# Every second group of value matmuls half a key tile earlier in an attention of 2,048 tokens

## The edit

`weigh` is called at every odd tile in both kernels, for the same two tiles of exponentials. At tiles 3, 7, 11 and 15 the call moves from behind both heads' pairs to between the pair of head 0 and that of head 1; at tiles 1, 5, 9 and 13 it stays. Three and five pairs thus stand between groups in turn, where four stood before.

```diff
@@ -1382,6 +1382,10 @@
                             if m % 32 == 0:
                                 pe.wait_ge(s["ring_out"], qmax_slot(u + 2) + 1)
                             max_scores(m)
+                        if k % 4 == 3 and h == 0:
+                            v, kp = divmod(u * (TILES // 2) + (k - LAG) // 2, TILES // 2)
+                            if v >= 0:
+                                weigh(v, kp)
                     if k == 2 and u >= 1:
                         dsum(u - 1)
                     if k == 5 and u >= 1 and u % PAIRS == 0:
@@ -1393,7 +1397,7 @@
                         qsel(u + 2, ring(qmax_slot(u + 2)), True).then_inc(s["qsel_done"], 1)
                     if k == 13 and u + 1 < UNITS:
                         with_max(u + 1)
-                    if k % 2 == 1:
+                    if k % 4 == 1:
                         v, kp = divmod(u * (TILES // 2) + (k - LAG) // 2, TILES // 2)
                         if v >= 0:
                             weigh(v, kp)
```

## The program it belongs to

```python
q = (x @ Wq + bq).reshape(b, s, H, HD)
k = (x @ Wk + bk).reshape(b, s, H, HD)
v = (x @ Wv + bv).reshape(b, s, H, HD)
scores = jnp.einsum('bqhd,bkhd->bhqk', q, k) / jnp.sqrt(jnp.float32(HD))
attn = jax.nn.softmax(scores, axis=-1)
o = jnp.einsum('bhqk,bkhd->bqhd', attn, v).reshape(b, s, d) @ Wo + bo
```

## Baseline

| | before |
|---|---|
| median of 3 runs | 1020.71 us |
| profiled execution | 1020.56 us, span 1018.7 us |
| TensorE busy | 770.5 us (76%) |
| VectorE busy | 703.4 us (69%) |
| ScalarE busy | 458.2 us (45%) |
| chain that ended last, by engine | TensorE 55%, VectorE 21%, ScalarE 9%, GpSimd 8% |
| chain, line of `weigh` (L1328) | 13% |
| chain, line of `scores` (L1315) | 11% |

### Its profile

How to read it: one execution, slowest core, us unless ns; L and a number is a source line. 1 busy time by engine, 2 the same in 40 slices (tenths; PEclk the granted TensorE clock), 3 DMA queues, 4 the chain that set the end, 5 groups by cost and what they waited for, 6 DMA issues and landing times.

```text
span 1018.7 us, 13666 instructions
## 1 busy us (share of the span) xinstructions
PE 770.5 (76%) x4771; PEld 421.2 (41%) x4771; DVE 703.4 (69%) x2243; ACT 458.2 (45%) x889; POOL 189.7 (19%) x169
## 2 busy tenths in 40 slices
PE   0627868899999999999999864692552786878997
PEld 0223334433333334333433253692351565454443
DVE  4899346788888887888788023342679999833565
ACT  0404233377777777777777720471220232514000
POOL 7892130000000000000000005005413123504000
PEclk9867967699999999999999965696665665958999
DMA  3508600400000000000000001211000000010000
GB/s 106 213 6 33 32 1 0 166 1 1 1 1 1 1 1 1 1 2 1 1 1 1 1 1 36 75 38 45 11 2 0 2 2 1 0 42 0 11 11 21
DMA packets 16724, 22.14 MB, mean 22 GB/s; under 512 B 2561, under 2 KB 14097, under 8 KB 15761
## 3 DMA queue, kind: packets, MB, share of 16 engines
q1 hardware_dynamic: 15120, 18.13, 8.4%
q0 software_dynamic: 1536, 3.15, 1.1%
HBM read 17.67 MB, written 5.11 MB: 22 GB/s over the span
## 4 chain that ended last, share of the span: by engine, by line
PE 55%; DVE 21%; ACT 9%; POOL 8%; issue 5%; DMA 2%; ACTq 0%; SPq 0%; DVEq 0%; POOLq 0%
PE banks L1328 13%; PE banks L1315 11%; PE banks L1655 6%; ACT s_probs L567 4%; DVE s_normed L1085 2%; DVE s_normed L1091 2%; PE banks L1466 2%; ACT s_scratch L567 2%; POOL s_normed L361 2%; PE banks L1475 2%; PE banks L1260 2%; PE banks L1353 2%; PE banks L1221 2%; DVE s_w_rwkv L1094 2%; DVE s_w_rwkv L1080 2%
## 5 line engine op out<-in xcount | busy, mean ns | idle before, releaser
L824 DVE TENSOR_REDUCE s_mq<-banks 128x1 f32<-128x512 f32 x512 | 316.0, 683 | 48.0 <-PE banks L1260 47.8
L1315 PE MATMUL banks<-s_klo,s_kstack 64*128 64x512 f32 x512 | 186.2, 450 | 32.3 <-ACT s_probs L567 22.0
L567 ACT ACTIVATE s_probs<-banks 128x512 f32<-128x512 f32 x344 | 179.3, 601 | 58.5 <-PE banks L1315 58.5
L1260 PE MATMUL banks<-s_kstack,s_qmax 64*128 64x512 f32 x512 | 192.4, 464 | 6.4 <-DVE s_mq L824 5.0
L1315 PEld LDWEIGHTS banks<-s_klo,s_kstack 64*128 64x128 f32 x512 | 83.7, 187 | 188.2 <-ACT s_probs L567 101.3
L567 ACT ACTIVATE s_scratch<-banks 128x512 f32<-128x512 f32 x168 | 87.2, 602 | 27.7 <-PE banks L1315 27.7
L1179 PE MATMUL banks<-s_ident,s_scratch 128*128 128x128 f32 x160 | 33.8, 369 | 85.2 <-DVE s_scratch L726 36.9
L1260 PEld LDWEIGHTS banks<-s_kstack,s_qmax 64*128 64x128 f32 x512 | 84.7, 190 | 20.2 <-DVE s_mq L824 14.7
L1328 PE MATMUL banks<-s_probs,s_vals 128*32 128x512 f32 x688 | 92.5, 610 | 0.0
L1179 PEld LDWEIGHTS banks<-s_ident,s_scratch 128*128 128x128 f32 x160 | 24.7, 187 | 94.1 <-POOL s_scratch L429 34.4
L389 POOL TENSOR_TENSOR s_scratch<-s_scratch,s_normed 128x512 f32<-128x512 f32 x3 | 3.9, 1285 | 313.2 <-ACT s_scratch L554 313.2
(11 more groups left out here) (284 smaller groups left out, 1386.7 us busy)
## 6 DMA issues: line engine op xcount, KB each, us to landing
s_scratch<-in_moe_w SPq DMA_DIRECT2D x2, 2048.0 KB, 9.8
s_vals<-in_gp SPq DMA_DIRECT2D x2, 1024.0 KB, 7.9
slots_in<-in_zrow SPq DMA_DIRECT2D x1, 1472.0 KB, 46.6
slots_out<-s_scratch SPq DMA_DIRECT2D x11, 128.0 KB, 1.8
s_scratch<-in_pe SPq DMA_DIRECT2D x1, 1024.0 KB, 5.3
s_probs<-in_sel SPq DMA_DIRECT2D x1, 1024.0 KB, 4.8
s_vals<-in_w_ex SPq DMA_DIRECT2D x1, 1024.0 KB, 4.8
out_h<-s_resid SPq DMA_DIRECT2D x4, 256.0 KB, 2.3
```

The costliest lines, as they stand in the source:

```text
L567: act.activation(prob(m)[:, h, :], ring(score_slot(u, k, h)), ACT.Exp, scale=HD ** -0.5).then_inc(s["ring_out"], 1)
L824: dve.tensor_reduce(mq[:, 2 * t + h, kq:kq + 1], mbank(m), AX.X, ALU.max).then_inc(s["mxr_done"], 1)
L1260: pe.matmul(mbank(m), QM[u % 2][head_rows(h), t * P:(t + 1) * P], KST[head_rows(h), u % PAIRS, kq * CT:(kq + 1) * CT], start=True, stop=Tr ...
L1315: pe.matmul(ring(r), KST[head_rows(h), u % PAIRS, k * P:(k + 1) * P], QE[u % 2][head_rows(h), :], start=True, stop=True, tile_position=(64 ...
```

## A guess before measuring

TensorE's order of work was taken to bound the stage; 0.19 us gained in each of 64 stretches gave 12 us, less a quarter for VectorE 9 us, so 1011.7 us, with 1006 to 1019 us in 8 of 10 cases.

## Timing with the edit

Faster: a run takes 1.6% less time than it did.

| | before | with the change |
|---|---|---|
| first comparison, median of 6 runs each | 1021.51 us | 1005.0 us (1001.7 to 1007.34) |
| ratio, 95% interval | | 0.9837 [0.9815, 0.9858] |
| second comparison (11 and 6 runs) | 1018.28 us | 1006.54 us (1004.23 to 1008.09) |
| ratio, 95% interval | | 0.9883 [0.9862, 0.9904] |
| profiled execution, span | 1018.7 us | 1003.0 us |

The kernel is faster by 16.5 us in the first comparison and by 11.7 us in the second. The profiled span is 15.7 us shorter, of which the value groups' stretch gives 13.5 (388.2 against 374.7 us).

A forecast was written before the change was run, and what follows sets the result against it.

The forecast's parts named there:

- the quarter: On VectorE, row maxima that lag hold maximum matmuls and scores up: a quarter off the 12 us gain, leaving 9 us.
- 5.13 us against 5.32, a gain of 0.19: On TensorE, four tiles with three and five pairs between value groups take 5.13 us against 5.32, a gain of 0.19.
- 0.96: On TensorE, three pairs need no ring wait and end about 0.96 us after their start, before the value group.
- 0.59: Between TensorE and ScalarE, the first exponential follows 0.59 us after its score starts.
- with 64 such stretches on the path, 12 us: Over the stage, 64 four-tile stretches on the path, each gaining 0.19 us, give 12 us.
- The slower end that was feared: Groups of three and five maxima starve VectorE, then queue: 0.06 us lost per stretch, 4 us, 1025 us; slower by over 0.2%: 0.09.

## Review

### Why the forecast had the right mechanism and too small a gain

The forecast was 1011.7 us, a gain of 9, with a range from 1006 to 1019 us; the kernel took 1005.0 us, a gain of 16.5 in that comparison, and 1006.54 us, a gain of 11.7, in a second one. It was added up as 12 us from the spacing of the groups, less a quarter for VectorE. The direction and the mechanism held; the sizes of three terms did not. The step that failed is the quarter: 3 us were taken off where some 1 us was lost, and the attention gave 12.8 us in place of 9. The other 3.7 us of the first comparison came from outside the attention, for which the range had no room; it was too narrow by 1 us.

**The main cause.** TensorE lost a ring wait in every second stretch between value groups. Two stretches with four pairs each took 5.33 us; stretches of five and three pairs take 3.10 and 1.89, together 4.99 us. The idle time in front of the scores fell from 32.3 to 10.2 us. From one group's start to the next, units 1 to 14 became 11.3 us shorter (344.35 to 333.04), the last unit 1.3 us (21.70 to 20.37), and the first 0.2 us (20.96 to 20.77, the first from a kernel that changed the last unit alone): 12.8 us. In the first unit the granted clock rose to full 0.9 us after the first group's start in that kernel and 1.6 us after it with the change; at an equal clock the gain would be some 0.6 us, an estimate from 1.0 us gained behind its first stretch and 0.4 lost in it. That it is mainly the uneven spacing, and not the early place, was shown by a kernel with all groups early and four pairs between them: its plain stretch was 2.61 us, two of them 5.22 against 5.33 in the kernel before and 4.99 with the change, and units 1 to 14 took 344.71 us, as it lost 0.64 us in each stretch with the `dsum` matmuls. The Trainium skill, page "Perfetto Trace Analysis", section "Optimization Strategy", says that the same gap repeating on the busiest engine can mean too few buffers for the next tile. The trace agrees in that the gap, 0.28 us, was a wait for one of three banks; here the order of work removed every second one with the banks as they were.

**The step "5.13 us against 5.32, a gain of 0.19".** The forecast had this for two plain stretches, one with three pairs and one with five. The gain is 0.34 us (5.33 less 4.99). In the trace of the change three pairs pass in 0.89 us from their first score to the group (420.12 to 421.01), not 0.96, since the group starts 0.07 us ahead of the modelled end of the last matmul; and the five-pair stretch takes 3.10 where the sum had 3.17, mainly since its first exponential starts 0.54 us after the score, not 0.59.

**The step "with 64 such stretches on the path, 12 us".** The forecast counted four such pairs of stretches in each of 16 units. The count was too high, which hid the first error. One of the four has the `dsum` matmuls, whose weights wait for ScalarE's copy anyway: there the two stretches went from 6.13 to 6.32 us, a loss of 0.19. The others gained 0.29 to 0.36. The sum of a clean unit (no layer-norm work, no output projection) is 0.79 us, close to four times 0.19, by two errors that cancel: that 12 us came so near to 12.8 is luck. Putting the one group beside `dsum` back behind both heads shortened the two stretches to 6.13 us and units 1 to 14 from 333.12 to 331.30; the kernel took 1004.17 us against 1006.54, with intervals that overlap.

**The step "I take off a quarter" for VectorE.** The forecast took 3 of the 12 us off, for row maxima that come late and hold the scores up. That was too much. The units that lag are those in which VectorE also does layer-norm work: five of the six gained 0.58 to 0.63 us where clean ones gained 0.79, together some 1 us (5 times 0.2), not 3. With each maximum taken over half the keys, units 1 to 14 were 4.3 us shorter than with the change, 3.5 of it in the qsel stretches of the six units with layer-norm work, 0.8 in the stretches with `with_max`, and none in the plain ones; part of this lag was there before, since the kernel before took 24.49 and 24.33 us in two such units against 24.02.

**The slower end that was feared** (VectorE starved and then behind with three and five maxima in turn, 1025 us) did not come: plain stretches were 3.10 and 1.89 us with full and with half maxima.

**What the sum left out.** The attention accounts for 12.8 us, which gives 1008.7 us from the median of the kernel before in the first comparison and 1005.5 us in the second. The first comparison brought 3.7 us more and the second 1.1 us less, from outside the attention, whose code is unchanged. Two traces of the changed kernel differ by 4.5 us behind the last group (427.5 and 432.0 us): the granted clock stayed at full speed until 9.7 us after that group's start in one and 4.0 us in the other. By the mean granted clocks, 0.846 of 1003.0 us and 0.840 of 1006.2 us, the clock stood at half for 309 and 322 us (twice the missing share of the span). A kernel with the change in the last unit alone had a clock that fell 4.4 us after the last group began, so a denser last unit is not what held it. Reckoned in the same way over the runs, the clock stood at half for 311 us on average with the change in the first comparison (6 runs), against 322 us in the one run of the kernel before whose clock is known; in the second comparison for 319 us with the change (6 runs) and 312 before (11 runs). Behind the last maxima of the kernel with all groups early a stretch of four scores and a group took 4.07 us at half clock and 2.61 at full, so a microsecond at half loses some 0.36 us, by an estimate from these two. The 11 us less in the first comparison are then worth some 4 us, and the 7 us more in the second cost some 3 us: the two comparisons part from 12.8 us in these directions. That the 3.7 us of the first comparison are chance is likely by this, but not shown, since the clock of the other runs of the kernel before is not known there. The range should have had some 3 us to either side for this.

The Trainium skill, page "TensorE: Matmul & The Clock Gate", section "What's actually happening", says that the same kernel can have different numbers of slow matmuls at its start from run to run. The 309 and 322 us at half clock show such a scatter over the whole program.

### What to carry to other kernels

Where one engine issues short work through a small ring and a long block after every n pieces, write out one period with its waits: the consumer drains the ring during the block, so here a stretch of three pairs, no more than the banks, had no ring wait, and one of five paid one idle time of 0.22 us for both of its extra pairs. Uneven spacing, 3 and 5 with three banks, can beat 4 and 4 (4.99 against 5.33 us). Check each stretch that has extra work in it on its own, since a wait that hides there already cannot be saved again, and give the range the scatter of the stages that the change does not touch.

### What the runs showed of the hardware

With all groups early and four pairs apart, the granted clock fell to half (1.2 GHz) inside the last unit, at 568.7 us, and came back only at 596.0 us; TensorE had been busy for 14.31 of the 16 us from 550 to 566 us. Just ahead of the fall a stretch of four scores and a group took 2.61 us, behind it 4.07. In the kernel before, with TensorE busy for 13.82 of the same 16 us and 18.17 of the next 22, the clock stayed at full speed (2.4 GHz) until behind the last group:

```profile
550.00:566.00 16.00, 13.82 (x85) 4.80 (x83) 8.92 (x20) 12.04 (x24) 0.00 (x0) 1.00 0.01 1
566.00:588.00 22.00, 18.17 (x109) 6.05 (x105) 0.49 (x2) 17.45 (x35) 0.00 (x0) 1.00 0.00 0
```

The last unit of the kernel with all groups early took 11 us longer than that of the kernel before. The cause of this fall was not settled. What the engine did before it differs in one place: some 2 us ahead of the fall TensorE was idle for 0.94 us in front of the `dsum` matmuls, in the kernel before for 0.29 us. These are the rows of the kernel with all groups early and of the kernel before:

```profile
566.87 1.08 PE L1353 MATMUL banks<-s_selo,s_scratch 128*128 128x34 f32 x8 [0.94 <-ACT s_scratch L539]
```

```profile
569.50 1.08 PE L1353 MATMUL banks<-s_selo,s_scratch 128*128 128x34 f32 x8 [0.29 <-ACT s_scratch L539]
```

No run tested whether this is the cause. The Trainium skill, page "TensorE: Matmul & The Clock Gate", section "A second HAM failure mode: psum-queue depth-cycling", says of another kernel that short idle times between groups of matmuls, while banks are cycled, made the clock go up and down. Both kernels here have such gaps in front of scores from 557 us on (0.45 us with all groups early, 0.51 to 0.52 us before), and the clock fell in one of them alone, so the runs do not show this to be the cause.
